# Attention scores from the rotated operands where they lie: two 32-row products per head in place of one 64-row product behind a transfer

## The diff under test

The transfers and `rotT` go. Each head's score is now two accumulating products of 32 rows, cosine and sine, in one of four row groups, each group with a bank of its own; the four score banks are one set, so the scores of a pair wait for the mask of the pair before. `rot` keeps both halves. The order of the programs of TensorE, VectorE and ScalarE changes with it.

```diff
-                for x in range(2):
-                    sp.wait_ge(rot_done, 4 * hf + 2 * x + 2)
-                    for c in range(2):
-                        sp.dma_start(rotT[:, x, c::2, hf * HN:(hf + 1) * HN],
-                                     rot[64 * c:64 * c + 64, x, :, :, :]).then_inc(rotT_in[x][hf], 16)
...
             def scores(p):
...
-                for a in range(NA):
-                    for e in range(2):
-                        b = 2 * p + e
-                        for c in range(2):
-                            rows = slice(64 * c, 64 * c + 64)
-                            last = nc.tensor.matmul(ps[64 * e:64 * e + N, B_SCORE + 2 * (p % 2) + c, a * N:(a + 1) * N],
-                                                    rotT[rows, 1, a, b * N:(b + 1) * N],
-                                                    rotT[rows, 0, a, b * N:(b + 1) * N], start=True, stop=True)
+                pe.wait_ge(rot_done, 4 * hf + 4)
...
+                    pe.wait_ge(em_done, p)
+                for k in range(KD):
+                    for cs in range(2):
+                        for e in range(2):
+                            cols = slice((2 * p + e) * N, (2 * p + e + 1) * N)
+                            for j in range(HG):
+                                rows = slice(DH * j, DH * (j + 1))
+                                last = nc.tensor.matmul(ps[64 * e:64 * e + N, B_SCORE + j, k * N:(k + 1) * N],
+                                                        rot[rows, 1, cs, k, cols], rot[rows, 0, cs, k, cols],
+                                                        start=cs == 0, stop=cs == 1)
...
ScalarE's program
             silu(1, 1, 1)
+            gate(1, 0)
             weights_round(0)
             squares(0)
+            gate(1, 1)
             squares(1)
-            gate(1, 0)
-            gate(1, 1)
             weights_T(0)
             weights_round(1)
             weights_T(1)
             xh_out(0)
             squares(2)
             weights_T(2)
...
VectorE's program
             weight_scales(0)
+            rotate(1, 0)
             values(1, 0)
             values(1, 1)
+            rotate(1, 1)
             mask_scores(0)
-            rotate(1, 0)
+            values(1, 2)
             mask_scores(1)
-            rotate(1, 1)
...
TensorE's program
             scores(0)
+            value_proj(1, 2)
             scores(1)
+            value_proj(1, 3)
             mix(0)
             scores(2)
-            value_proj(1, 2)
+            channel_proj("u", 1, 0)
             mix(1)
             scores(3)
-            value_proj(1, 3)
+            sum_squares(0)
             mix(2)
-            sum_squares(0)
+            channel_proj("u", 1, 1)
+            scores(4)
             mix(3)
-            channel_proj("u", 1, 0)
-            channel_proj("u", 1, 1)
             out_proj(0)
+            scores(5)
             transpose_weights(0)
-            scores(4)
+            mix(4)
             sum_squares(1)
-            scores(5)
+            scores(6)
             out_proj(1)
+            mix(5)
             transpose_weights(1)
-            mix(4)
-            scores(6)
+            scores(7)
             transpose_ln2(0)
-            mix(5)
+            mix(6)
             transpose_weights(2)
-            scores(7)
             transpose_ln2(1)
-            mix(6)
             sum_squares(2)
             mix(7)
             out_proj(2)
```

More of the change, by code:

```diff
@@ L52 @@
 TILE_QUARTER = [(min(P * (i + 1), T) - 1) // QN for i in range(TT)]
-NA = H // 2
+HG = H // KD
 LN_EPS, RMS_EPS, Q_EPS = 1e-5, 1e-6, 1e-8
@@ L132, in vit_block @@
         trig = sb("trig", [P, 2, KD, N])
-        mask = sb("mask", [P, 2, NA, N])
+        mask = sb("mask", [P, HG, KD, N])
         act_qk = sb("act_qk", [P, 2, KD, HN])
-        rot = sb("rot", [P, 2, 2, KD, HN])
-        rotT = sb("rotT", [P, 2, NA, T])
+        rot = sb("rot", [P, 2, 2, KD, T])
         v = sb("v", [P, 2 * PAIRS, D])
@@ L139, in vit_block @@
         u = sb("u", [P, KD, T])
-        em = sb("em", [P, 2, 2, NA, N])
+        em = sb("em", [P, 2, HG, KD, N])
         y = sb("y", [P, KD, T])
@@ L171, in vit_block @@
         xh = xraw[:, 0:2 * KD * T].rearrange("p (s t) -> p s t", t=T)
-        hT = rotT[:, :, :, :].rearrange("p a b t -> p (a b) t")
-        q2 = rot[:, :, :, :, :].rearrange("p a b c t -> p (a b c t)").bitcast(BF16).rearrange("p (f t) -> p f t", t=T)
+        hT = rot[:, :, :, :, :].rearrange("p a b c t -> p (a b c) t")
+        q2 = sb("q2", [P, FT, T], BF16)
         res = y
@@ L203, in vit_block @@
         rot_done = sem("rot_done")
-        rotT_in = [[sem(f"rotT_in{x}{hf}") for hf in range(2)] for x in range(2)]
         score_done, em_done, pv_done = sem("score_done"), sem("em_done"), sem("pv_done")
@@ L235, in vit_block @@
         n_early = len(acc_order)
-        acc_order += [("v", 1, 2), ("v", 1, 3), ("ssq", 0)]
-        acc_order += [("u", 1, m) for m in range(KD)] + [("out", 0), ("wT", 0), ("ssq", 1), ("out", 1), ("wT", 1)]
-        acc_order += [("ln2", 0), ("wT", 2), ("ln2", 1), ("ssq", 2), ("out", 2)]
+        acc_order += [("v", 1, 2), ("v", 1, 3), ("u", 1, 0), ("ssq", 0), ("u", 1, 1), ("out", 0), ("wT", 0)]
+        acc_order += [("ssq", 1), ("out", 1), ("wT", 1), ("ln2", 0), ("wT", 2), ("ln2", 1), ("ssq", 2), ("out", 2)]
         n_late = len(acc_order)
@@ L456, in _ @@
             for hd in range(H):
-                nc.scalar.activation(mask[:, hd % 2, hd // 2, :], cst[:, S_TRIL:S_TRIL + N], ACT.Exp,
+                nc.scalar.activation(mask[:, hd % HG, hd // HG, :], cst[:, S_TRIL:S_TRIL + N], ACT.Exp,
                                      scale=rowe[:, R_SLOPE + hd:R_SLOPE + hd + 1]).then_inc(mask_done, 1)
@@ L687, in rotate @@
                     dve.wait_ge(acc_read_act, read_value("qk"[x], hf, 1))
-                    if hf:
-                        dve.wait_ge(rotT_in[x][0], 32)
                     tab = trig[:, cs, :, :].unsqueeze(2).to_broadcast([P, KD, HB, N])
-                    V.tensor_tensor(rot[:, x, cs, :, :].rearrange("p k (b n) -> p k b n", n=N),
+                    V.tensor_tensor(rot[:, x, cs, :, hf * HN:(hf + 1) * HN].rearrange("p k (b n) -> p k b n", n=N),
                                     act_qk[:, x, :, :].rearrange("p k (b n) -> p k b n", n=N), tab,
@@ L705, in mask_scores @@
                 s = p % 2
-                V.tensor_tensor(em[0:64 + N, s, :, :, :].rearrange("p c a n -> p c (a n)"),
-                                ps[0:64 + N, B_SCORE + 2 * s:B_SCORE + 2 * s + 2, 0:NA * N],
-                                mask[0:64 + N, :, :, :].rearrange("p c a n -> p c (a n)"),
+                V.tensor_tensor(em[0:64 + N, s, :, :, :].rearrange("p j k n -> p j (k n)"),
+                                ps[0:64 + N, B_SCORE:B_SCORE + HG, 0:KD * N],
+                                mask[0:64 + N, :, :, :].rearrange("p j k n -> p j (k n)"),
                                 ALU.mult).then_inc(em_done, 1)
@@ L767, in _ @@
             weight_scales(0)
+            rotate(1, 0)
             values(1, 0)
             values(1, 1)
+            rotate(1, 1)
             mask_scores(0)
-            rotate(1, 0)
+            values(1, 2)
             mask_scores(1)
-            rotate(1, 1)
+            values(1, 3)
+            weight_max(1, 0, 1)
             mask_scores(2)
-            values(1, 2)
             gated(0)
             mask_scores(3)
[L778 to L781, removed]
             weight_max(1, 1, KD)
             weight_scales(1)
+            rms_stat(0)
+            mask_scores(4)
+            gated(1)
+            mask_scores(5)
             residual(0)
@@ L786, in _ @@
             ln2_stats(0)
+            mask_scores(6)
             ln2_max(0)
-            mask_scores(4)
-            mask_scores(5)
             residual(1)
             ln2_apply(0)
+            gated(2)
+            mask_scores(7)
             ln2_stats(1)
             ln2_max(1)
-            mask_scores(6)
             ln2_apply(1)
-            gated(2)
-            mask_scores(7)
             rms_stat(2)
@@ L958, in scores @@
                 hf = p // PAIRS
[L959 to L965, removed]
+                pe.wait_ge(rot_done, 4 * hf + 4)
+                if p == 0:
+                    for bank in range(B_SCORE, B_SCORE + HG):
                         pe.wait_ge(*acc_read(last_in_bank(bank, n_early)))
                 else:
-                    pe.wait_ge(em_done, p - 1)
-                for a in range(NA):
-                    for e in range(2):
-                        b = 2 * p + e
-                        for c in range(2):
-                            rows = slice(64 * c, 64 * c + 64)
-                            last = nc.tensor.matmul(ps[64 * e:64 * e + N, B_SCORE + 2 * (p % 2) + c, a * N:(a + 1) * N],
-                                                    rotT[rows, 1, a, b * N:(b + 1) * N],
-                                                    rotT[rows, 0, a, b * N:(b + 1) * N], start=True, stop=True)
```

(4 more changed lines are left out.)

## The program it belongs to

```python
def _lrpe(xh, theta, n):
    th = (theta * jnp.arange(n, dtype=xh.dtype).reshape(1, n, 1))[None]
    return jnp.concatenate([xh * jnp.cos(th), xh * jnp.sin(th)], axis=-1)
...
q = _lrpe(silu(q), theta, n)
k = _lrpe(silu(k), theta, n)
mask = jnp.exp(slope_rate * tril)
energy = jnp.einsum('bhne,bhme->bhnm', q, k) * mask[None]
out = jnp.einsum('bhnm,bhmd->bhnd', energy, v)
out = u * _srmsnorm(out.transpose(0, 2, 1, 3).reshape(b, n, hd))
out = out @ out_w.T + out_b
```

## The kernel as it stood

| what | before |
|---|---|
| time, median of 3 (range) | 87.67 us (86.7 to 89.55) |
| time of the profiled execution | 87.22 us |
| its span | 85.3 us |
| TensorE matmul busy | 69.5 us (81%) |
| VectorE busy | 55.7 us (65%) |
| ScalarE busy | 42.0 us (49%) |
| transfers `rotT<-rot` | 8, 296 KB, median 4.3 us to landing |
| score products (L974) | 256 records, 4.2 us busy |
| granted TensorE clock | 0.9 or more in all 40 slices |

### One profiled run, no edit

One profiled execution on the slowest core, in us unless ns is written; L12 is line 12 of the kernel. 1 busy time (PEld: TensorE's weight loads), 2 busy tenths in 40 slices (PEclk: granted clock), 3 DMA queues, 4 the chain that ended last, 5 costly groups with the idle time before them and its releaser, 6 DMA issues.

```text
span 85.3 us, 2232 instructions
## 1 busy us (share of the span) xinstructions
PE 69.5 (81%) x890; PEld 52.4 (61%) x892; DVE 55.7 (65%) x149; ACT 42.0 (49%) x72; POOL 30.2 (35%) x67
## 2 busy tenths in 40 slices
PE   3996899999889999686997899899976896675520
PEld 1461788886879999574894778688552542253310
DVE  0000856678829991389993399267968899793780
ACT  0500995757463065640242984720464499894000
POOL 6000023146620698900027522025307301399600
PEclk9999999999999999999999999999999999999999
DMA  1999999992000799103996000000000000000025
GB/s 15 297 294 375 411 388 376 407 410 88 0 0 8 146 279 230 40 12 72 243 250 131 12 0 8 0 8 0 0 0 0 8 0 0 4 0 0 0 99 185
DMA packets 5370, 10.22 MB, mean 120 GB/s; under 512 B 496, under 2 KB 3824, under 8 KB 5104
## 3 DMA queue, kind: packets, MB, share of 16 engines
q1 hardware_dynamic: 4928, 9.64, 36.5%
q10 hardware_dynamic: 432, 0.45, 1.6%
HBM read 6.53 MB, written 0.61 MB: 84 GB/s over the span
## 4 chain that ended last, share of the span: by engine, by line
PE 29%; DVE 20%; DMA 7%; POOL 5%; issue 5%; DVEq 1%; ACT 1%; SPq 1%; POOLq 0%
PE ps L917 12%; DMA rotT<-rot 7%; DVE hmx L857 7%; PE ps L1016 5%; PE ps L974 3%; DVE rot L882 3%; PE ps L1041 2%; PE ps L1006 2%; POOL rotT L425 2%; PE ps L993 2%; DVE y L888 2%; DVE rot L691 2%; POOL deq L407 1%; PE ps L1032 1%; DVE stats L742 1%
## 5 line engine op out<-in xcount | busy, mean ns | idle before, releaser
L924 PE MATMUL ps<-wtok,xraw 128*128 128x256 f32 (+1 forms) x60 | 15.5, 408 | 1.2 <-DMA xraw<-patches 1.2
L924 PEld LDWEIGHTS ps<-wtok,xraw 128*128 128x128 f32 (+1 forms) x60 | 11.3, 195 | 4.5 <-DMA wtok<-w_tok 2.8
L345 POOL TENSOR_TENSOR rstd<-veps,minus_half 128x1 f32<-128x1 f32 (+2 forms) x9 | 5.6, 622 | 19.6 <-DVE veps L608 15.9
L909 PE MATMUL ps<-filler 128*128 128x512 bf16 x30 | 9.3, 443 | 1.6 <-POOL filler L329 1.3
L574 ACT ACTIVATE rotT<-ps,deq 128x592 f32<-128x592 f32 x8 | 6.0, 854 | 2.3 <-DVE hmx L857 2.3
L345 POOL TENSOR_TENSOR rrms<-rms,minus_half 128x1 f32<-128x1 f32 (+1 forms) x4 | 2.4, 590 | 13.5 <-DVE rms L724 13.5
L1167 PE MATMUL ps<-rot,wq 128*128 128x296 bf16 x32 | 4.6, 290 | 3.0 <-DVE rot L882 1.8
L691 DVE TENSOR_TENSOR rot<-act_qk,trig 128x592 f32<-128x592 f32 x8 | 5.8, 768 | 1.6 <-ACT act_qk L490 1.6
L909 PEld LDWEIGHTS ps<-filler 128*128 128x128 bf16 x32 | 3.4, 112 | 5.0 <-issue 1.4
L630 DVE TENSOR_SCALAR ang<-small 128x37 f32<-128x37 f32 x2 | 0.5, 244 | 8.4 <-DMA small<-early 8.4
L1153 PE MATMUL ps<-q,wq 128*128 128x296 bf16 x32 | 4.9, 290 | 1.3 <-DVE q L850 0.8
(11 more groups left out here) (117 smaller groups left out, 165.4 us busy)
## 6 DMA issues: line engine op xcount, KB each, us to landing
rotT<-rot SPq DMA_DIRECT2D x8, 296.0 KB, 4.3
xraw<-patches SPq DMA_DIRECT2D x3, 384.0 KB, 7.7
wq<-w_qkvu SPq DMA_DIRECT2D x2, 512.0 KB, 8.5
w1s<-w SPq DMA_DIRECT2D x1, 1024.0 KB, 11.1
w2s<-w SPq DMA_DIRECT2D x1, 1024.0 KB, 13.3
out<-y SPq DMA_DIRECT2D x4, 148.0 KB, 1.9
v_odd<-v SPq DMA_DIRECT2D x2, 256.0 KB, 5.6
wtok<-w_tok SPq DMA_DIRECT2D x1, 384.0 KB, 6.5
```

Of the source, the lines that this page charges most:

```text
L345: return nc.gpsimd.tensor_tensor(dst, src, minus_half[0:n, 0:dst.shape[1]], ALU.pow)
L909: nc.tensor.matmul(ps[:, bank, :], filler[:, 0:P], filler[:, :], start=True, stop=True)
L924: last = nc.tensor.matmul(ps[0:n, acc_bank("tok", i), 0:D], x_tile(i)[:, k, :], wtok[:, k, :], start=k == 0, stop=k == KF - 1)
```

## Expected

TensorE, nearly full from 36 to 57 us, was taken to set the end. Terms -0.5 + 2.0 - 0.5 + 1.1 + 0.4 = +2.5, less perhaps 0.7 for smaller waits, left +1.8: 89.5 us, 87.4 to 91.2 in 8 of 10 cases.

## Timing with the edit

New time over old: 1.0671, so slower.

The changed kernel took 94.43 us (median; 92.85 to 101.08) beside 87.71 us for the kernel before: a ratio of 1.0671, 95% interval 1.0472 to 1.087. It is slower, by 6.7 us in the medians; the forecast had +1.8.

A forecast was written before the change was run, and what follows sets the result against it.

The forecast's parts named there:

- the term for the scores: TensorE's score products: twice as many records, in eight array tiles for four, cost 0.1 us a pair, 0.4 over the last four.
- Slower: Whole kernel: slower by over 2% had chance 0.51, within 2% 0.41, faster by over 2% 0.08.
- The first sum of squares: On TensorE: starts 2.0 us late, waiting for squares queued on ScalarE until about 44.0 us; 0.5 us of that returns.
- The gap ahead of the mix (scores times values) of pair 6: On TensorE: the mix waits for squares behind a transpose's copy on ScalarE, 0.60 + 0.52 = 1.1 us.
- the transfers were hidden: Transfers ahead of the scores: other products cover them, so removing them gives only about 0.5 us.

## Review

### Why the prediction was right in its direction and wrong in its size

**The main cause.** The kernel got slower mostly because every score became two products in place of one, on an engine that was the bottleneck there. With the new order kept whole and one 64-row product per score in place of the two (it sums rows of two heads, so it serves for its time alone), the kernel took 89.86 us beside 93.97 us for the changed kernel and 87.65 us for the kernel before on the same chip: 4.1 of the 6.3 us go with the second product. It is the number and not the 32 rows: with two 64-row products it took 94.22 us, 1.0762 times the kernel before, where the changed kernel takes 1.0737 times.

**The step that failed** is the term for the scores, which the forecast put at 0.1 us a pair, 0.4 over the last four, for twice as many records in eight array tiles in place of four. A group of 16 products (32 records) took 0.42 us from start to next work, a group of 32 products takes 0.69: 0.27 us a pair, at the full clock, in all eight pairs, so about 2.2 us. No row stood behind the 0.1; the forecast named only the step from four tiles to eight. Eight are cheaper than four, 0.30 to 0.41 against 0.45 us for 32 records and 0.70 against 0.79 for 64, but not half. The Trainium skill (TensorEngine Tiling, section "Tiling Modes") lists 4 independent tiles for 64x64 and 8 for 32x64; the trace agrees that more tiles help, by a factor of 1.1 to 1.5 here, and not by 2.

**What the forecast left out** are pauses of TensorE with no wait that the profile names. Two traces of the changed kernel have 1.25 and 0.86 us of them, and 1.04 and 1.13 us, in the middle of score groups. The kernel before has them too, 0.81, 0.51 and 0.33 us in the same stretch, the first inside a score group. With one 64-row product in the new order a single one of 0.33 us is left, so beside that kernel the second product costs some 1.8 us of pauses; with groups 0.25 us longer, 2.0 us over eight, that is an estimate of 3.8 of the 4.1 us, from traces whose clocks differ. With four of TensorE's waits filled with dummy products and the clock full, the kernel with two products was 3.4 us behind the one with one product by the third output projection; there longer groups are 2.0 us and two pauses 1.27 and 1.02, part of which falls where the other kernel waits or works more dummies.

No run varied what these stops wait for. The traces speak for the loading of instructions. From one stop to the next there are 125 to 127 product records, or twice as many: 126 in the kernel before, from the fourth scores to the first weight transposes, and 126 in the changed kernel, from the fourth scores to the fifth. The queue that loads instructions made 9 transfers in place of 7. And in the nine traces that have such stops all nineteen end 1.2 to 1.7 us after one of its transfers ended: in the changed kernel's first trace transfers ended at 42.37 and 47.12 us, and the groups went on at 43.85 and 48.45.

**The clock** was the other omission: the forecast took the full clock of the profiled execution before for granted. After stretches with little TensorE work the granted clock fell from 1.0 to 0.5, which are 2.4 and 1.2 GHz, and an output projection took 2.07 in place of 1.08 us. The Trainium skill (TensorE: Matmul & The Clock Gate, section "What's actually happening") says that activity releases the throttle and shows these two states; the traces agree, with 1.00 and 0.50 in the stretches between changes. With dummy products in two waits around 37 to 44 us the fall moved from 47 to 60 us, and with four waits filled in this way it did not come before 86 us. With one product per score and no dummies the fall came as well, so it goes with the slack of the new order. It was not the main cause: with four waits filled the kernel with two products still took 93.39 us. Its price differs from execution to execution; 101.08 and 100.19 us, the longest, had it for 27 us and about 24 us of their traces, and with one product, filling the waits took the ratio to the kernel before, each on its own chip, from 1.0269 to 1.0156, about 1 us, dummies included.

**What was right, and how far.** Slower was right, and the new order by itself does cost time. With one product, waits filled and the clock full, the ratio to before was 1.0156 (1.0084 to 1.0227), 1.4 us of 87.25; the forecast without its scores term is +1.4 too. That these agree is partly luck: this kernel lost nothing to the pauses that cost the kernel before 1.65 us, which no term counted, and its dummies add work.

Inside the sum the sizes were mixed. The first sum of squares was forecast 2.0 us late, behind a queue on ScalarE, the gate (the copy of u out of its bank) and the rounding of the first weight matrix. It came 9.01 us after the first scores in place of 6.03, so 3.0 us late, but it waited for the squares for 0.66 us only: TensorE's own longer groups, its projections and the pause had used up the rest. TensorE finished the projection that the gate reads 5.8 us after the first scores and not 4.8, with groups of 0.69 us for 0.45 and projections of 0.9 to 1.0 for 0.81. With the weight rounding put back ahead of the gate the first sum of squares still came 8.36 us after the first scores, and the kernel took 93.85 beside 93.97 us. With one product the queue shows as it was forecast: a wait of 1.81 us, and the first sum of squares 8.53 us after the first scores, 2.5 us late.

The gap ahead of the mix (scores times values) of pair 6, whose squares queue behind a copy on ScalarE, was forecast at 1.1 us, and TensorE is idle for 1.11 us there in the changed kernel's trace. That the transfers were hidden, worth some 0.5 us, was read from the trace before and not tested: no run takes them away alone.

**What stays open.** Of the 5.2 us between two products and one with filled waits, the traces locate 3.4; the two profiled executions differed by 92.58 - 89.58 = 3.0, and the rest is in executions without a trace. The pauses were not taken away by themselves, nor was the fall of the clock without adding work.

### What to carry to other kernels

Price a small product by its count: take the start-to-next-work time of a whole group from the trace, and where the number doubles, count on nearly twice the time (from 0.45 to 0.79 us with 64 rows, from 0.30 or 0.41 to 0.70 us with 32); more row groups did not pay for twice the products. A transfer that other work covers is worth the wait that it ends, by the trace before 0.47 us, and not its length in the chain of waits; no run here tested that by itself. Before taking work off an engine or reordering it, ask which stretches it leaves slack: here the slack cost half the clock for the 3 to 27 us behind it.

### What the runs showed of the hardware

TensorE's clock fell without one long gap: in the changed kernel's trace TensorE was busy for 1.19 of the 3 us from 42 to 45 us, with single gaps of 1.25 and 0.66 us, the clock fell at 47.2 us, and the half clock lasted 27 us, through a stretch in which TensorE was busy without a break (50 to 60 us).

TensorE stopped for 0.3 to 1.3 us without a named wait at distances of 125 to 127 product records or twice that, and each of nineteen such stops ended 1.2 to 1.7 us after a transfer of the queue that loads instructions; with one product per score fewer of them show (one of 0.33 us) than with two (1.25 and 0.86 us).

GpSimd's eight scalings of the first weight took 3.68 us before and 5.82 us after, when VectorE's rotations (two tensors from SBUF, 1.42 and 1.70 us) had been moved beside them. The Trainium skill (GPSIMD Engine Reference, section "Specifications") says that the two share their SBUF interfaces and contend where VectorE has two SBUF inputs; the trace agrees, with 2.1 us lost to 3.1 us of rotations. It cost nothing here, since ScalarE took that weight up only at 42.41 us.
